# Two sums of convolution tap tables computed by GpSimd in six pieces instead of by VectorE in two instructions, in the first phase of a graph-network layer

## The chip, the cores and the metric

One core of one Trainium2 chip runs the kernel. The time is the device time of one execution in microseconds; the median of three runs of the kernel before is 1931.08 us. Five engines run beside each other and meet only at semaphores: TensorE (PE), VectorE (DVE), ScalarE (ACT), GpSimd (POOL) and SyncE (SP), which issues most DMA transfers.

## The reference

For 32 batches of 512 nodes with 256 features, h is the layer norm of x, cut off at zero. One graph layer is applied to h and its result is added to x. Cut to what matters:

```python
h = relu(layernorm(x))                       # (32, 512, 256)
c = relu(bn1(conv1d(h, conv1_w)))            # kernel width 1, 256 -> 256
c = bn2(conv1d(c, conv2_w, pad=8))           # kernel width 17
x_conv = relu(c + h)
s = h @ w_se.T + b_se
A = exp(-(sq_i + sq_j - 2 s s^T)) * adj
x_nmp = A @ relu(h @ w_msg.T + b_msg)
gates = GRU(concat(x_conv, x_nmp), h)        # w_ih, b_ih, w_hh, b_hh
out = x + gates
```

The 17 taps of `conv2_w` are what the changed sums read. The second convolution is not computed tap by tap: it is split by phase and by differences of its input into 27 smaller convolutions ("leaves") of 2 or 3 taps each, and their weights are sums and selections of the 17 taps.

## The kernel before

The work runs in two phases. `convolution_phase` computes the layer norm, the first convolution and the second one for four groups of eight batches, 27 leaves a group; `gate_phase` computes the rest, batch by batch. Matrix operands are split into a high f16 part and a rest, three products each.

The change lies in the opening of `convolution_phase`, ahead of the first product of leaf 0 (`pe_product`, L574). In it the first eight batches go through a hand-written pipeline, and each engine's order is the order of its program:

- SP loads x of the eight batches, `conv1_w`, and the tap tables: `even` (taps 0 to 7, in y_room), `odd` (taps 8 to 15, in spare) and the last tap, each table tap 512 f32 a partition.
- DVE runs `for i in range(G + 2)` (L1134). Turn i holds `dve_norm(i)` (L326 to L332: a reciprocal and four small two-input steps of 4 elements a partition, linked by semaphores; the last gives `ln_ready`), `dve_stats(i + 1)` (L301, L305, and L307, the variance that ACT's root waits for), and `dve_first_split(i - 2)` (L391, one input in PSUM). At i == 4 behind these stands the **pair sum** `pair = even + odd` (L1153, 128x4096), at i == 6 behind `tap_norm_diagonal` the **common sum** `gbc = pair[0::2] + pair[1::2]` (L1157, 128x2048). At i == 8 `tap_scale` and `dve_tap_sum(0)` (L687), the first reader of `gbc`, are ahead of the split.
- GpSimd (POOL): `pool_rows(j)` (L347) applies the layer norm to x in place, four instructions of 256 elements a batch, once `ln_ready` says that the batch's norm is done. In `j == 0` it also computes a bound for the first layer. Behind the eight batches stand `output_bound` (it waits for the tap scale) and two DMAs for a bias.
- PE: turn i transposes batch i - 1 (`pe_turn`, L364), which waits for all four row instructions of that batch and for the split of two batches before, and then multiplies batch i - 3 with `conv1_w` (`pe_conv1`, L442), which waits for the split of that batch and for ACT to have emptied the PSUM bank. At i == 7 a small matmul (L1335) spreads the norm that the tap scale is worked out from.
- ACT: turn i takes the square root for batch i (`act_root`, L312), copies batch i - 2 out of PSUM (L378, L380), squares a tap table in turns 2, 3 and 4 (L1001, for the norm of the taps), and writes y of batch i - 4 (`act_y_out`, L454). From turn 8 on it also makes the high parts of the first tap rows (`act_tap_high`, L705), which need `gbc` and the tap sum.

When y of all eight batches is written, DVE takes differences (L509) and the first product can start.

Of the kernel before, what the change touches and what calls it, by code (L numbers as in the profile page):

```python
# [29 lines left out]
ALU = mybir.AluOpType  # L30
# [173 lines left out]
def convolution_phase(nc, io, scratch, shared):  # L204
# [6 lines left out]
    with ctx:  # L211
# [34 lines left out]
        even, pair, odd, gbc, last_tap = halves["even"], halves["pair"], spare["odd"], spare["gbc"], spare["last"]  # L246
# [69 lines left out]
        def dve_norm(dve, j):  # L316

            dve.wait_ge(rt_ready, j + 1)
            wait(dve, hrow_ready, NB * (j - 1))
            k = [0]  # L320

            def step(ins):
                k[0] += 1
                ins.then_inc(ln_step, 1)
                dve.wait_ge(ln_step, LN_STEPS * j + k[0])
            step(nc.vector.reciprocal(r0[:, :], rt[:, :]))  # L326
            step(nc.vector.tensor_tensor(nt[:, :], r0[:, :], r0[:, :], ALU.mult))
            step(nc.vector.scalar_tensor_tensor(out=nt[:, :], in0=nt[:, :], scalar=-0.5, in1=ve[:, :],
                                                op0=ALU.mult, op1=ALU.mult))
            step(nc.vector.scalar_tensor_tensor(out=ln[j % 2][:, 0, :], in0=nt[:, :], scalar=1.5, in1=r0[:, :],  # L330
                                                op0=ALU.add, op1=ALU.mult))
            nc.vector.scalar_tensor_tensor(out=ln[j % 2][:, 1, :], in0=mv[:, :, 0], scalar=-1.0,  # L332
                                           in1=ln[j % 2][:, 0, :], op0=ALU.mult, op1=ALU.mult).then_inc(ln_ready, 1)
# [9 lines left out]
        def pool_rows(pool, j):  # L343

            pool.wait_ge(ln_ready, j + 1)
            for i in range(NB):
                nc.gpsimd.tensor_scalar(x_of(j)[:, i, :], x_of(j)[:, i, :], ln[j % 2][:, 0, i:i + 1], ln[j % 2][:, 1, i:i + 1],  # L347
                                        ALU.mult, ALU.add).then_inc(hrow_ready, 1)
# [110 lines left out]
        def pool_pads(pool, g, of):  # L459

            if g >= 2:
                for ob in range(KD):
                    pool.wait_ge(stored[ob], 16 * (g - 1))
            for w in (0, EW - 1):
                last = nc.gpsimd.memset(ys[g % 2][:, of, :, :, w * QB:(w + 1) * QB], 0.0)
            last.then_inc(pad_ready, 1)
# [258 lines left out]
        def sp_tap_load(sp, leaf):  # L725
# [7 lines left out]
        gbc_ready, scales_ready, conv1_ready = sem("gbc_ready"), sem("scales_ready"), sem("conv1_ready")  # L733
# [24 lines left out]
        s = {n: sem(n) for n in ("pool_step bn_ready bn_inverse cbound_ready cb_out cb_in ones_ready vec_in mb_in raw1_in raw2_in0 raw2_in1 raw2_in2 id_in dve_step "  # L758
                                 "act_step veps_ready root_ready w1_scaled norm_ready diag_ready row_ready "
                                 "turned w1_high w1_rest pairs_ready squared w2_summed w2_rooted wdiag_ready norm_spread w2_scaled").split()}  # L760
# [111 lines left out]
        def _(pool):  # L872
# [11 lines left out]
            def plink(ins):  # L884

                pool_steps[0] += 1
                ins.then_inc(s["pool_step"], 1)
                pool.wait_ge(s["pool_step"], pool_steps[0])
# [4 lines left out]
            def batch_norm_roots():  # L893
                pool.wait_ge(s["vec_in"], 16)
                plink(nc.gpsimd.tensor_scalar(veps[:, :, :], vt[:, :, 3, :], EPS, None, ALU.add))
                nc.gpsimd.tensor_copy(work[:, :, :], veps[:, :, :]).then_inc(s["veps_ready"], 1)
# [13 lines left out]
            def first_layer_bound():  # L910
                pool.wait_ge(s["id_in"], 16)
                pool.wait_ge(s["norm_ready"], 1)
                plink(nc.gpsimd.tensor_tensor(bound[:, :], small["norm"][:, :], small["w1inv"][:, :], ALU.mult))
                plink(nc.gpsimd.tensor_scalar(t1[:, :], bn[:, 0, :], 0.0, None, ALU.max))
                plink(nc.gpsimd.tensor_scalar(t2[:, :], bn[:, 0, :], -1.0, 0.0, ALU.mult, ALU.max))
                plink(nc.gpsimd.tensor_tensor(t1[:, :], t1[:, :], t2[:, :], ALU.add))
                plink(nc.gpsimd.tensor_scalar(bound[:, :], bound[:, :], 16.25, None, ALU.mult))
                plink(nc.gpsimd.tensor_tensor(bound[:, :], bound[:, :], t1[:, :], ALU.mult))
                plink(nc.gpsimd.tensor_scalar(t1[:, :], veps[:, 0, :], 0.0, None, ALU.max))
                plink(nc.gpsimd.tensor_scalar(t2[:, :], veps[:, 0, :], -1.0, 0.0, ALU.mult, ALU.max))  # L920
                plink(nc.gpsimd.tensor_tensor(t1[:, :], t1[:, :], t2[:, :], ALU.add))
                plink(nc.gpsimd.tensor_tensor(bound[:, :], bound[:, :], t1[:, :], ALU.add))
                for ob in range(KD):
                    nc.gpsimd.tensor_scalar(diag[ob][:, :], ident[:, :], bound[:, ob:ob + 1], None, ALU.mult)\
                        .then_inc(s["diag_ready"], 1)

            def output_bound():
                pool.wait_ge(s["w2_scaled"], 1)
                pool.wait_ge(s["bn_ready"], 1)
                plink(nc.gpsimd.tensor_scalar(t1[:, :], bn[:, 1, :], 0.0, None, ALU.max))  # L930
                plink(nc.gpsimd.tensor_scalar(t2[:, :], bn[:, 1, :], -1.0, 0.0, ALU.mult, ALU.max))
                plink(nc.gpsimd.tensor_tensor(t1[:, :], t1[:, :], t2[:, :], ALU.add))
                plink(nc.gpsimd.tensor_scalar(small["cbound"][:, :], t1[:, :], w2big[:, 0:1], None, ALU.mult))
                plink(nc.gpsimd.tensor_scalar(t1[:, :], conv2_bias[:, :], 0.0, None, ALU.max))
                plink(nc.gpsimd.tensor_scalar(t2[:, :], conv2_bias[:, :], -1.0, 0.0, ALU.mult, ALU.max))
                plink(nc.gpsimd.tensor_tensor(t1[:, :], t1[:, :], t2[:, :], ALU.add))
                cb = small["cbound"][:, :]
                plink(nc.gpsimd.tensor_scalar(cb, cb, ymax[:, 0:1], 6.0 * P, ALU.mult, ALU.mult))
                plink(nc.gpsimd.tensor_tensor(cb, cb, t1[:, :], ALU.add))
                nc.gpsimd.tensor_scalar(cb, cb, 16.25, None, ALU.add).then_inc(s["cbound_ready"], 1)  # L940

            pool_pads(pool, 0, slice(0, HB))
            batch_norm_roots()
            batch_norm_scales()
            for j in range(G):
                pool_rows(pool, j)
                if j == 0:
                    first_layer_bound()
            output_bound()
            for c in range(2):  # L950
                pool.dma_start(gw["msg_bias"][:, c, :], io["b_msg"].partition_broadcast(P)).then_inc(s["mb_in"], 16)
# [110 lines left out]
        def _(dve):  # L1062
            v = nc.vector
# [49 lines left out]
            def first_layer_rests():  # L1113
                for u in range(KD):
                    dve.wait_ge(s["w1_high"], u + 1)
                    v.tensor_tensor(w1l[:, :, u * P:(u + 1) * P], wt_bank[u][:, 0:KD, :], w1h[:, :, u * P:(u + 1) * P],
                                    ALU.subtract).then_inc(s["w1_rest"], 1)
# [16 lines left out]
            for i in range(G + 2):  # L1134
                if i < G:
                    dve_norm(dve, i)
                if i + 1 < G:
                    dve_stats(dve, i + 1)
                if i == 0:
                    first_layer_rests()  # L1140
                if i == 5:
                    tap_sum_of_squares()
                if i == G:
                    tap_scale()
                    dve_tap_sum(dve, 0)
                if i >= 2:
                    dve_first_split(dve, i - 2)
                if i == 2:
                    first_layer_scales()
                if i == 4:  # L1150
                    for k in range(2):
                        dve.wait_ge(s[f"raw2_in{k}"], 16)
                    v.tensor_tensor(pair[:, :, :], even[:, :, :], odd[:, :, :], ALU.add).then_inc(s["pairs_ready"], 1)  # L1153
                if i == 6:
                    tap_norm_diagonal()
                    dve.wait_ge(s["pairs_ready"], 1)
                    v.tensor_tensor(gbc[:, :, :], pair[:, 0::2, :], pair[:, 1::2, :], ALU.add).then_inc(gbc_ready, 1)  # L1157
            for p in range(2):
                dve_tap_rest(dve, p)
            for leaf in range(3):  # L1160
# [870 lines left out]
```

## Time and profile before

| what | value |
|---|---|
| median of 3 runs | 1931.08 us (1929.5 to 1931.26) |
| the profiled execution | 1929.1 us, span 1927.3 us |
| instructions | 27271 |
| PE busy | 1858.5 us, 96% of the span |
| DVE busy | 1567.2 us, 81% |
| ACT busy | 1043.5 us, 54% |
| POOL busy | 294.9 us, 15% |
| DMA | 224.85 MB, mean 117 GB/s |

The busy shares are means over the whole span. Which engine holds up the others in a given stretch is read from the idle time ahead of an instruction and from what ended it, shown in square brackets in the timeline. Times in timelines are from the start of the span.

### The profile page before, as it was taken

Reading aid. Unit: us, or ns where it says so; the run is one execution under the profiler, and the core shown is the slowest. Engines: PE = TensorE matmul, PEld = TensorE weight load, DVE = VectorE, ACT = ScalarE, POOL = GpSimd, SP = SyncE. Lnnn points to the kernel's source line nnn. Section 1 sums busy time; section 2 is a strip of 40 time slices with the busy share of each in tenths; the row PEclk is TensorE's granted clock in tenths of the full one; section 3 lists DMA queues with packets and bytes.
Section 4 is the critical chain, followed back from the end, with each engine's and each line's share of the span. In section 5 each row is a group of like instructions: output and inputs, shape, how many; then the busy total and the mean of one; then the engine's idle time right before and its main releaser. Section 6 shows DMA issues by size and latency. Waiting matters only on the chain.

```text
span 1927.3 us, 27271 instructions
## 1 busy us (share of the span) xinstructions
PE 1858.5 (96%) x8996; PEld 911.0 (47%) x8996; DVE 1567.2 (81%) x2073; ACT 1043.5 (54%) x1425; POOL 294.9 (15%) x283
## 2 busy tenths in 40 slices
PE   4889999999999999989999999999999999999997
PEld 2334444444444444534454545455454545545453
DVE  7799988787878689858888888888888888888884
ACT  6647864475448413555555555555555555555552
POOL 4100000000000000012222131222212131221212
PEclk9999999999999999989999999999999999999999
DMA  6333336443634473374363544535353443536341
GB/s 241 102 120 142 126 121 224 137 134 135 223 122 141 139 204 106 102 189 85 70 127 66 107 89 87 109 76 120 65 117 79 99 97 78 118 68 124 70 88 22
DMA packets 264634, 224.85 MB, mean 117 GB/s; under 512 B 142213, under 2 KB 224922, under 8 KB 264314
## 3 DMA queue, kind: packets, MB, share of 16 engines
q1 hardware_dynamic: 249258, 194.26, 40.7%
q10 hardware_dynamic: 14848, 29.36, 4.2%
q0 software_dynamic: 464, 0.40, 0.2%
q8 instruction: 37, 0.61, 0.1%
q14 instruction: 27, 0.22, 0.0%
HBM read 157.39 MB, written 66.59 MB: 116 GB/s over the span
## 4 chain that ended last, share of the span: by engine, by line
PE 55%; DVE 0%; ACT 0%; POOL 0%; POOLq 0%; issue 0%; DVEq 0%; ACTq 0%
PE pg L1884 38%; PE px L1935 9%; PE pu L1912 4%; PE pu L1902 2%; PE pu L1925 2%; POOL al L1553 0%; DVE mg L1776 0%; POOLq L1389 0%; ACT L1636 0%; ACT ah L1641 0%; DVE mg L1773 0%; ACT lin_right L1623 0%; ACT sf L1620 0%; ACT sf L1619 0%; DVE nn L1717 0%
## 5 line engine op out<-in xcount | busy, mean ns | idle before, releaser
L574 PE MATMUL kpair<-chs,wring 128*128 128x512 f16 x1984 | 603.2, 381 | 11.9 <-DVE work_room L615 6.9
L574 PE MATMUL kpair<-cls,wring 128*128 128x512 f16 x992 | 377.1, 380 | 0.0
L574 PEld LDWEIGHTS kpair<-chs,wring 128*128 128x128 f16 x1984 | 192.8, 97 | 248.9 <-issue 15.1
L1553 POOL TENSOR_TENSOR al<-ex,ah 128x512 f16<-128x512 f32 x128 | 163.7, 1279 | 699.3 <-ACT ah L1641 699.3
L1884 PE MATMUL pg<-nh,y_room 128*128 128x512 f16 x768 | 259.8, 379 | 0.1
L1884 PE MATMUL pg<-ch,y_room 128*128 128x512 f16 x768 | 259.8, 379 | 0.0
L488 ACT ACTIVATE chs<-work_room 128x1048 f16<-128x1048 f32 (+1 forms) x104 | 112.1, 1078 | 253.5 <-PE kpair L574 206.4
L1788 DVE SCALAR_TENSOR_TENSOR ex<-ex,mask_t 128x512 f32<-128x512 f32 x128 | 138.0, 1078 | 49.4 <-ACT ex L1636 45.2
L1641 ACT ACTIVATE ah<-ex 128x512 f16<-128x512 f32 x128 | 80.6, 630 | 174.7 <-DVE ex L1788 171.0
L574 PEld LDWEIGHTS kpair<-cls,wring 128*128 128x128 f16 x992 | 96.7, 98 | 114.9 <-issue 2.6
L1884 PE MATMUL pg<-cl,y_room 128*128 128x512 f16 x384 | 145.5, 379 | 0.0
L1884 PE MATMUL pg<-nl,y_room 128*128 128x512 f16 x384 | 145.5, 379 | 0.0
L494 DVE TENSOR_TENSOR cls<-work_room,chs 128x1048 f16<-128x1048 f32 (+1 forms) x104 | 129.6, 1246 | 17.8 <-ACT chs L488 17.8
L1561 POOL TENSOR_TENSOR out_t<-turned,out_t 128x512 f32<-128x512 f32 x64 | 96.6, 1510 | 252.5 <-DVE turned L1740 252.5
L1884 PE MATMUL pg<-spare,y_room 128*128 128x512 f16 x559 | 133.7, 379 | 0.0
L1884 PE MATMUL pg<-hh,y_room 128*128 128x512 f16 x384 | 127.3, 379 | 0.0
L509 DVE TENSOR_TENSOR work_room<-work_room 128x1048 f32<-128x1048 f32 (+2 forms) x88 | 118.5, 1346 | 0.3
L1884 PEld LDWEIGHTS pg<-nh,y_room 128*128 128x128 f16 x768 | 75.1, 98 | 91.2 <-DVE nl L1704 0.8
L1884 PEld LDWEIGHTS pg<-ch,y_room 128*128 128x128 f16 x768 | 75.1, 98 | 87.2 <-DVE cl L1804 0.4
L1935 PE MATMUL px<-ah,mh 128*128 128x512 f16 x256 | 98.9, 386 | 2.6 <-POOL al L1553 2.6
L1608 ACT ACTIVATE zg<-pg,gate_bias,gate_half 128x512 f32<-128x512 f32 x64 | 49.6, 775 | 91.3 <-PE pg L1884 91.3
L1935 PE MATMUL px<-al,mh 128*128 128x512 f16 x256 | 98.2, 384 | 0.0
(290 smaller groups left out, 3231.4 us busy)
## 6 DMA issues: line engine op xcount, KB each, us to landing
wring<-tap_scratch SPq DMA_DIRECT2D x57, 512.0 KB, 3.5
wring<-tap_scratch SPq DMA_DIRECT2D x24, 768.0 KB, 4.3
conv_scratch<-y_room ACTq DMA_DIRECT2D x8, 2048.0 KB, 11.7
spare<-h_scratch SPq DMA_DIRECT2D x32, 512.0 KB, 4.9
spare<-in_adj SPq DMA_DIRECT2D x64, 256.0 KB, 6.4
out_t<-in_x SPq DMA_DIRECT2D x128, 128.0 KB, 3.0
xc_t<-conv_scratch SPq DMA_DIRECT2D x32, 512.0 KB, 8.5
adj_t<-in_adj SPq DMA_DIRECT2D x64, 256.0 KB, 7.0
```

The lines of the kernel that those rows point to most:

```text
L488: nc.scalar.activation(chs[:, leaf % XRING, :, leaf_span(p)], source(leaf), ACT.Copy).then_inc(ch_ready, 1)
L494: nc.vector.tensor_tensor(cls[:, leaf % XRING, :, n], source(leaf), chs[:, leaf % XRING, :, n], ALU.subtract)\
L509: nc.vector.tensor_tensor(out, a, b, ALU.subtract).then_inc(diff_ready, 1)
L574: last = nc.tensor.matmul(kp[(2 * leaf + ob) % KRING][:, :, :], w[:, t, k, ob * P:(ob + 1) * P], x[:, :, k, t * QB:(t + E) * QB], start=(i ...
L1553: nc.gpsimd.tensor_tensor(al[m % 2][:, :], ex[m % 2][:, :], ah[m % 2][:, :], ALU.subtract)\
L1561: nc.gpsimd.tensor_tensor(t, turned[f][:, :].rearrange("p (b r) -> p b r", r=SQ), t, ALU.add)\
L1608: A(zg[f][:, :], pg[BANK[k]][:, :], ACT.Tanh, bias=gate_bias[:, 2 + f:3 + f], scale=gate_half[:, 2 + f:3 + f]).then_inc(act_gate, 1)
L1641: A(ah[m % 2][:, :], ex[m % 2][:, :], ACT.Copy).then_inc(ah_ready, 1)
L1788: v.scalar_tensor_tensor(out=ex[m % 2][:, :], in0=ex[m % 2][:, :], scalar=float(2 ** A_TOP), in1=mask_t[:, m, :], op0=ALU.mult, op1=ALU.mu ...
L1884: last = mm(bank, w, t, start=(j == 0), stop=(j == len(steps) - 1))
L1912: last = mm(pu[1 + m // 2][:, (m % 2) * D:(m % 2 + 1) * D], h, w, start=(j == 0), stop=(j == len(steps) - 1))
L1935: last = mm(px[c][:, :], w[:, m, cols], t[m % 2][:, :], start=(m == 0 and j == 0), stop=(m == NB - 1 and j == 2))
```

## The change

VectorE's two sums go. GpSimd gets them as six additions of 128x1024 f32 (two taps of 512 each): two pieces of the pair sum behind the rows of batch 3, two behind the rows of batch 4, and the two pieces of the common sum behind the rows of batch 5. The waits for the two tables move to GpSimd; the semaphore for the pairs counts to 4 there, and `gbc_ready` is incremented by the last piece, as it was by the sum. No table changes its place, and no DMA is added or moved.

```diff
@@ block.gpsimd
+            def pair_sums(half):
+
+                pool.wait_ge(s[f"raw2_in{0}"], 16)
+                pool.wait_ge(s[f"raw2_in{1}"], 16)
+                for a in range(4 * half, 4 * half + 4, 2):
+                    nc.gpsimd.tensor_tensor(pair[:, a:a + 2, :], even[:, a:a + 2, :], odd[:, a:a + 2, :], ALU.add)\
+                        .then_inc(s["pairs_ready"], 1)
+
+            def common_sums():
+
+                pool.wait_ge(s["pairs_ready"], 4)
+                nc.gpsimd.tensor_tensor(gbc[:, 0:2, :], pair[:, 0:4:2, :], pair[:, 1:4:2, :], ALU.add)
+                nc.gpsimd.tensor_tensor(gbc[:, 2:4, :], pair[:, 4:8:2, :], pair[:, 5:8:2, :], ALU.add).then_inc(gbc_ready, 1)
...
                 pool_rows(pool, j)
                 if j == 0:
                     first_layer_bound()
+                if j in (3, 4):
+                    pair_sums(j - 3)
+                if j == 5:
+                    common_sums()
@@ block.vector
                 if i == 2:
                     first_layer_scales()
-                if i == 4:
-                    for k in range(2):
-                        dve.wait_ge(s[f"raw2_in{k}"], 16)
-                    v.tensor_tensor(pair[:, :, :], even[:, :, :], odd[:, :, :], ALU.add).then_inc(s["pairs_ready"], 1)
                 if i == 6:
                     tap_norm_diagonal()
-                    dve.wait_ge(s["pairs_ready"], 1)
-                    v.tensor_tensor(gbc[:, :, :], pair[:, 0::2, :], pair[:, 1::2, :], ALU.add).then_inc(gbc_ready, 1)
```

## Rows read from the trace of the kernel before

**Rows 1.** Busy time by stretch: start:end, length, busy time and instructions, PEclk.
```profile
0.00:72.70 72.70, 37.80 (x170) 21.00 (x170) 52.22 (x159) 51.62 (x65) 28.17 (x72) 0.95 0.54 186
72.70:845.00 772.30, 752.21 (x3564) 352.00 (x3564) 643.15 (x841) 409.33 (x506) 7.66 (x19) 0.99 0.44 146
845.00:1927.30 1082.30, 1068.50 (x5263) 537.98 (x5263) 871.86 (x1075) 582.53 (x855) 259.06 (x192) 0.99 0.45 91
```

**Rows 2.** Timeline of DVE and ACT: start us, us, instruction, [idle before <- releaser].
```profile
26.54 3.63 ACT L1001 ACTIVATE work_room<-spare 128x4096 f32<-128x4096 f32 x1
...
31.36 0.16 DVE L327 TENSOR_TENSOR nt<-r 128x4 f32<-128x4 f32 x1
...
34.76 0.22 ACT L312 ACTIVATE rt<-ve 128x4 f32<-128x4 f32 x1
...
35.45 4.41 DVE L1153 TENSOR_TENSOR y_room<-y_room,spare 128x4096 f32<-128x4096 f32 x1
...
42.61 0.42 DVE L307 TENSOR_SCALAR ve<-mv 128x4 f32<-128x4 f32 x1
...
43.06 0.21 ACT L312 ACTIVATE rt<-ve 128x4 f32<-128x4 f32 x1 [4.05 <-DVE ve L307]
...
48.61 2.28 DVE L1157 TENSOR_TENSOR spare<-y_room 128x2048 f32<-128x2048 f32 x1
```

**Rows 3.** Timeline of POOL: the rows of batches 3, 5 and 6.
```profile
27.92 2.17 POOL L347 TENSOR_SCALAR work_room<-work_room,ln 128x256 f32<-128x256 f32 x4 [3.92 <-DVE ln L332]
...
40.83 2.18 POOL L347 TENSOR_SCALAR work_room<-work_room,ln 128x256 f32<-128x256 f32 x4 [6.44 <-DVE ln L332]
45.18 2.18 POOL L347 TENSOR_SCALAR work_room<-work_room,ln 128x256 f32<-128x256 f32 x4 [2.17 <-DVE ln L332]
```

**Rows 4.** Timeline of ACT, PE and DVE, 47 to 73 us: the end of the first stretch.
```profile
47.41 0.21 ACT L312 ACTIVATE rt<-ve 128x4 f32<-128x4 f32 x1
...
49.33 2.34 ACT L454 ACTIVATE y_room<-c1p,conv_bias,conv_scale 128x512 f32<-128x512 f32 x2
...
50.81 0.38 PE L442 MATMUL c1p<-chs,w1h 128*128 128x512 f16 x1
...
53.40 0.38 PE L1335 MATMUL kpair<-wring 128*128 128x128 f32 x2
...
56.54 1.15 ACT L705 ACTIVATE wring<-tap_sum,w2scale 128x1024 f16<-128x1024 f32 x1 [0.89 <-DVE tap_sum L687]
...
72.74 0.61 PE L574 MATMUL kpair<-chs,wring 128*128 128x512 f16 x1 [4.05 <-DVE cls L494]
```

**Rows 5.** GpSimd's two-input additions by line: duration ns min/median/max, first and last start.
```profile
L1553 POOL TENSOR_TENSOR al<-ex,ah x128: 1147/1243/1477, 846.3 to 1889.9; 128x512 f16<-128x512 f32 x128
L1561 POOL TENSOR_TENSOR out_t<-turned,out_t x64: 1279/1306/1738, 878.6 to 1920.9; 128x512 f32<-128x512 f32 x64
L918 POOL TENSOR_TENSOR bound<-bound,poolwork x1: 197/197/197, 17.0 to 17.0; 128x2 f32<-128x2 f32 x1
```

**Rows 6.** Timeline, 19 to 23 us: DVE's small steps beside GpSimd's rows.
```profile
19.65 2.19 POOL L347 TENSOR_SCALAR side<-side,ln 128x256 f32<-128x256 f32 x4
19.77 0.44 DVE L328 SCALAR_TENSOR_TENSOR nt<-nt,ve 128x4 f32<-128x4 f32 x1
...
20.24 0.16 DVE L330 SCALAR_TENSOR_TENSOR ln<-nt,r 128x4 f32<-128x4 f32 x1
20.44 0.33 DVE L332 SCALAR_TENSOR_TENSOR ln<-mv,ln 128x4 f32<-128x4 f32 x1
...
22.85 1.21 DVE L391 SCALAR_TENSOR_TENSOR cls<-turn_pair,chs 128x1024 f16<-128x1024 f32 x1
```

**Rows 7.** Timeline, 1412 to 1417 us, in the gate phase: two-input instructions of both.
```profile
1412.49 0.68 DVE L1788 SCALAR_TENSOR_TENSOR ex<-ex,mask_t 128x512 f32<-128x512 f32 x1
...
1415.04 1.74 POOL L1561 TENSOR_TENSOR out_t<-turned,out_t 128x512 f32<-128x512 f32 x1
1415.55 1.77 DVE L1788 SCALAR_TENSOR_TENSOR ex<-ex,mask_t 128x512 f32<-128x512 f32 x1
```

## What the change is predicted to do

> **What bounds the kernel now.** I read the table of stretches first: it splits the span at 72.70 us, where the first convolution product starts. Behind that point TensorE is busy 752.21 of 772.30 us and 1068.50 of 1082.30 us; before it, 37.80 of 72.70 us [rows 1]. Whatever delays the first product delays the end by as much, and work taken off VectorE later would be worth nothing. The change lies wholly in the first stretch, so I went on with its timeline, engine by engine.
>
> There DVE and ACT hand eight batches to each other. The pair sum at 35.45 takes 4.41 us; `dve_norm` of batch 5 stands behind it; its rows on GpSimd start at 40.83, the variance of batch 6 (L307) is written at 42.61 to 43.03, and ACT, which takes its work strictly in order, sat idle for 4.05 us for it before the square root of batch 6 [rows 2, 3]. From 43.06 on ACT sets the pace to the end of the phase, with little idle time: root of batch 7 at 47.41, third y output at 49.33, first tap part at 56.54 (0.89 idle), and behind the last y outputs the first product at 72.74, for which PE waited 4.05 us [rows 4]. The second sum, 2.28 us at 48.61 [rows 2], lies while ACT is busy, so its removal alone is worth nothing; its place in the gap goes to the norm of batch 7, which is not late now.
>
> **What the change removes.** Two DVE instructions, 4.41 and 2.28 us. If nothing took their place, the 4.05 us of ACT's idle time would be the gain: about 1925.1 us in the profiled execution. No DMA is moved. GpSimd's waits for the two tables cost nothing, since its first piece comes after 30.1 us and ACT has been squaring the second table since 26.54 (the DVE wait that is removed was nothing either).
>
> **What it adds.** Six GpSimd additions of 128x1024 f32 with two SBUF inputs. No row has that shape. The nearest are 128x512: 1147 ns at least with an f16 input and output, and 1279 ns at least all in f32, with one operand strided [rows 5]. A 128x2 addition takes 197 ns, so the launch is part of each. Bounds for a piece: 2 x 1.147 - 0.197 = 2.10 us below, 2 x 1.738 = 3.48 us above, the longest f32 one, which holds a wait for DVE. I take 2 x 1.147 = 2.29 us: contiguous like ours, and the launch counted twice makes up for f32 traffic; 2 x 1.279 = 2.56 is the upper end of the forecast's own range. The Trainium skill, GPSIMD Engine Reference, section Elementwise — side-by-side cycle accounting, has 4497 ns for 2048 f32 elements; half of it, an estimate by that page, is 2.25 us, and the sum would be 0.2 us less by it.
>
> Six pieces are 13.7 us, and GpSimd's own rows (4 instructions, 2.17 us per batch [rows 3]) stand behind them in its queue: rows 4 behind two pieces, rows 5 behind four, rows 6 behind all six. Behind those rows wait the transposes on TensorE.
>
> **The second price: DVE stops too.** The layer norm's small steps are held up by GpSimd. The rows of batch 1 run from 19.65 as four instructions of 0.55 us, so they change at 20.20 and 20.75. DVE's L328 starts at 19.77 and takes 0.44 instead of 0.16: it ends at 20.21. L330 at 20.24 passes in 0.16. L332 at 20.44 takes 0.33: it ends at 20.77 [rows 6]. L307 at 42.61 ends with the rows of batch 5, at 43.03 against 43.01 [rows 2, 3]. An instruction with one input in PSUM (L391) takes 1.21 us beside GpSimd [rows 6]. In the gate phase L1788 with two SBUF inputs takes 0.68 us alone, but 1.77 when it starts at 1415.55 within a GpSimd addition that ends at 1416.78, so 0.54 us behind its end [rows 7]. So L327, L328, L330 and L332 with two SBUF inputs, and L307, wait for the running GpSimd instruction, whatever its length; one further small step passes at the change. With pieces of 2.29 us each norm loses the rest of one piece and nearly all of the next. If no step passed at a change, each of the three norms would end about 0.2 us later: 0.6 us in the sum.
>
> The Trainium skill says this too, and speaks against the change: SBUF — State Buffer, section Who interferes with whom, has whichever of the two starts first hold the shared pair for its whole instruction, the other fully blocked. By that rule taken strictly L330 could not have passed inside the second row instruction. The trace let it pass, so here the rule is too strict by one step; by it alone the sum would be 0.6 us more.
>
> **The walk** (profiled execution; before in brackets). Small hops as now: 0.1 us from norm to rows.
> Rows 3 end at 30.09. Pieces to 32.4 and 34.7. L327 of batch 4 (31.36 [rows 2]) is held to 32.4, L328 passes, L330 is held to 34.7, L332 ends at 34.9. Rows 4: 35.0 to 37.2. Variance 5 is held to 37.2, so ACT's root of batch 5 comes at 37.3 (34.76 [rows 2], when ACT had only just come free), and its h output 3 and y output 1 behind it end 2.5 us later than now, at 41.6.
> DVE: split 2 to 38.4, norm 5: L327 at 38.5 held to 39.5, L330 held to 41.8, end 42.05 (40.7). Pieces 37.2 to 41.8. Rows 5: 42.15 to 44.3 (43.0). Variance 6 at 44.3, root 6 at 44.4 (43.06): 1.3 us late, though 4.41 us are gone.
> Two common sums 44.35 to 48.95. Split 3 44.4 to 45.6; norm 6: L327 at 45.8 held to 46.65, L330 held to 48.95, end 49.2 (45.1). Rows 6: 49.3 to 51.5 (47.4). Variance 7 is held to 51.5, so root 7 on ACT comes at 51.5 instead of 47.41: **4.1 us late**. From there ACT goes as in [rows 4]: h output 5, y output 3 at 53.4 (49.33), and conv1 of batch 4, 1.48 us behind its start, at 54.9 (50.81); turn 6, which waits for split 4, is done by 53.9. The norm row comes at 57.5 (53.40), the first tap part at 60.6 (56.54), the last y output and the first product 4.1 us late each. Norm 7 (no sum in front of it, GpSimd idle) and rows 7 gain 2 us of that back and it helps nobody, as the norm row comes later. Everything from 56.54 on is moved whole; GpSimd's output bound, its two DMAs and SP's bounds transfer too, as they wait for the tap scale.
>
> Sum: ACT's 4.05 us of idle time go, and it falls behind by 2.5 us at root 5, 2.8 more at root 6 and 2.8 more at root 7: 8.1 - 4.05 = +4.1 us on 1929.1. The profiled execution stands 2.0 us under the median of 1931.08, so the forecast there is 1931.08 + 4.1 = 1935.2 us.
>
> The forecast's own range: six pieces at 2.10 make it 1.1 less (+3.0), at 2.56 it is 1.6 more (+5.7), no step passing at a change adds 0.6; TensorE's longer pauses may lower its granted clock for some matmuls of conv1 (it did now: 0.95 mean in the first stretch [rows 1]), worth 0 to 0.9. So +3.0 to +7, 1934 to 1938.
>
> **Rivals.**
> A, **GpSimd's queue alone**: two-input additions don't hold DVE back. Rows 6 then end at 30.1 + 3 x 2.17 + 6 x 2.29 = 50.3 and turn 6 is done at 51.5, and conv1 of batch 4 at 51.5 against 50.81 [rows 4]: about +0.6, 1931.7. For it: no row shows a piece beside the norm's steps. Against: rows 7 show that pair of kinds.
> B, **the other side, faster**: a piece costs what single-input rows do and holds nobody. 0.543 us for 256 elements, of which 0.197 launch, gives 1.37 ns an element, 1.6 us a piece. Rows 6 end at 30.1 + 6.5 + 9.6 = 46.2, before now's 47.4, and ACT's 4.05 us mostly come back: -3.7, 1927.4. Below some 2.0 us a piece and without a hold the change begins to gain. Against: 1147 ns at least for 512 two-input elements in 128 records.
> C, **slow pieces**: 3.04 us each, held up by DVE or by f32 on three sides, which is twice the middle between L1561's median of 1306 ns and its maximum of 1738 [rows 5]: 6 x 0.75 = 4.5 more, +8.6, 1939.7; all at 3.48 would be +11.2. For it: DVE has more short steps beside the pieces than beside these. Against: the minimum of 1279.
> D, that the sums are late for their readers (the first tap sum): they end at 48.95, their reader starts at 55.20 now. No price, and I give it nothing.
>
> **How the numbers follow.** Forecast 0.58, A 0.20, B 0.07, C 0.15. A measurement of this kernel can tell about 0.2%, 3.9 us. The forecast at +4.1 sits just over that: some 0.36 of its 0.58 count as slower, 0.22 as no difference. Slower: 0.36 + C 0.15 = 0.51. Same: 0.22 + A 0.20 = 0.42. Faster: B, 0.07. The range leaves out B and most of C: from A less run spread, 1930.8, to 1938.8.
>
> **What would show it.** Right: pieces near 2.3 us at 30.1, 37.2 and 44.3; L327 and L330 of batches 4, 5, 6 with up to 2 us each instead of 0.16; ACT idle for about 2.3, 2.8 and 2.8 us before roots 5, 6 and 7 instead of 4.05 once; first product near 76.8. Wrong: L327 to L332 short beside the pieces (A or B); pieces at 1.6 or 3 us (B, C); or the first product moved without the end moving alike.

## The result and the profile after

The changed kernel takes 1934.03 us (median of 20 runs) against 1929.86 us before (20 runs): a ratio of 1.0020, 95% interval 1.0014 to 1.0027, so 2.7 to 5.2 us slower. The forecast was +4.1 us on 1931.08, the median of three runs, so 1935.2; the twenty runs put the kernel before 1.2 us lower. The profiled execution has a span of 1932.1 us, against 1927.3.

Timeline of the changed kernel, the four engines' instructions that answer to [rows 2 to 4] (start us, us, instruction, idle time before and who ended it):

```profile
27.15 2.18 POOL L347 TENSOR_SCALAR work_room<-work_room,ln 128x256 f32<-128x256 f32 x4 [3.93 <-DVE ln L332]
29.29 4.68 POOL L947 TENSOR_TENSOR y_room<-y_room,spare 128x1024 f32<-128x1024 f32 x2
34.49 2.17 POOL L347 TENSOR_SCALAR work_room<-work_room,ln 128x256 f32<-128x256 f32 x4 [0.51 <-DVE ln L332]
36.63 4.69 POOL L947 TENSOR_TENSOR y_room<-y_room,spare 128x1024 f32<-128x1024 f32 x2
41.83 2.18 POOL L347 TENSOR_SCALAR work_room<-work_room,ln 128x256 f32<-128x256 f32 x4 [0.51 <-DVE ln L332]
43.97 2.35 POOL L953 TENSOR_TENSOR spare<-y_room 128x1024 f32<-128x1024 f32 x1
46.28 2.37 POOL L954 TENSOR_TENSOR spare<-y_room 128x1024 f32<-128x1024 f32 x1
49.16 2.18 POOL L347 TENSOR_SCALAR work_room<-work_room,ln 128x256 f32<-128x256 f32 x4 [0.52 <-DVE ln L332]
...
30.59 1.08 DVE L327 TENSOR_TENSOR nt<-r 128x4 f32<-128x4 f32 x1
31.70 2.29 DVE L328 SCALAR_TENSOR_TENSOR nt<-nt,ve 128x4 f32<-128x4 f32 x1
34.03 0.16 DVE L330 SCALAR_TENSOR_TENSOR ln<-nt,r 128x4 f32<-128x4 f32 x1
34.22 0.16 DVE L332 SCALAR_TENSOR_TENSOR ln<-mv,ln 128x4 f32<-128x4 f32 x1
...
36.26 0.42 DVE L307 TENSOR_SCALAR ve<-mv 128x4 f32<-128x4 f32 x1
...
45.33 1.01 DVE L327 TENSOR_TENSOR nt<-r 128x4 f32<-128x4 f32 x1
...
46.37 2.29 DVE L328 SCALAR_TENSOR_TENSOR nt<-nt,ve 128x4 f32<-128x4 f32 x1
...
36.72 0.21 ACT L312 ACTIVATE rt<-ve 128x4 f32<-128x4 f32 x1 [2.50 <-DVE ve L307]
...
44.06 0.21 ACT L312 ACTIVATE rt<-ve 128x4 f32<-128x4 f32 x1 [3.11 <-DVE ve L307]
...
51.39 0.20 ACT L312 ACTIVATE rt<-ve 128x4 f32<-128x4 f32 x1 [3.03 <-DVE ve L307]
...
60.46 1.15 ACT L705 ACTIVATE wring<-tap_sum,w2scale 128x1024 f16<-128x1024 f32 x1 [0.87 <-DVE tap_sum L687]
...
76.25 0.61 PE L574 MATMUL kpair<-chs,wring 128*128 128x512 f16 x1 [3.98 <-DVE cls L494]
```

How to read it: a step of four elements a partition, L328, lasts 2.29 us, as long as the GpSimd addition beside it (2.34 us each, L947). It does no more work than the 0.16 us it takes alone; it stands and waits. ACT's one stall of 4.05 us [rows 2] has become three, 2.50, 3.11 and 3.03 us, each ahead of the root (L312) of the next batch.

The two executions don't start their pipeline at the same moment: the rows of batch 3 on GpSimd start at 27.92 us before [rows 3] and at 27.15 after, since the small load of `vec` (`in_norms`), which GpSimd's first instruction waits for, had landed 0.8 us sooner (L895 starts at 9.00 and 8.22). So all kernels are compared below by times counted from that event, the first GpSimd instruction behind the norm of batch 3. To root 7 on ACT it is 47.41 - 27.92 = 19.49 us before [rows 3, 4] and 51.39 - 27.15 = 24.24 us after: 4.75 us more. To the first product it is 72.74 - 27.92 = 44.82 and 76.25 - 27.15 = 49.10: 4.28 us more. From the first product to the end of the span it is 1854.6 us before and 1855.9 after, and between 1854.5 and 1857.3 in the experiments, with no order that follows their first phases; I take that for spread from run to run.

One caution on this way of counting. The six kernels with additions on GpSimd have the event at 26.64 to 27.15 us, the four without at 27.72 to 28.52. With one profile of each it can't be said whether that is chance. If it isn't, counting from the event makes the kernels with additions look 0.8 to 1.3 us slower against the kernel before than they are: from the start of the span the changed kernel's first product is 3.51 us later, not 4.28. The run times decide.

### The profile page after: what moved, and what is told of

Same layout as the page of the kernel before. It is cut to its first block, busy times and chain, and to the rows that moved or that the text cites. A ratio compares the mean times of both kernels' runs of the same rounds, so it can differ in the third digit from the quotient of the medians.

```text
span 1932.1 us, 27276 instructions
## 1 busy us (share of the span) xinstructions
PE 1859.3 (96%) x8996; PEld 910.7 (47%) x8996; DVE 1569.8 (81%) x2071; ACT 1043.4 (54%) x1425; POOL 308.9 (16%) x289
## 4 chain that ended last, share of the span: by engine, by line
PE 55%; DVE 1%; ACT 0%; POOL 0%; issue 0%; POOLq 0%; DVEq 0%; ACTq 0%
PE pg L1896 38%; PE px L1947 9%; PE pu L1924 4%; PE pu L1914 2%; PE pu L1937 2%; POOL al L1565 0%; DVE ex L1800 0%; ACT ex L1648 0%; DVE mg L1788 0%; ACT ah L1653 0%; POOLq L1401 0%; ACT L1648 0%; DVE mg L1785 0%; ACT lin_right L1635 0%; ACT sf L1632 0%
```

## The experiments

The theories. **Hold**: GpSimd's additions keep DVE's short two-input steps waiting. **Queue**: the additions only delay the rows behind them on GpSimd. **Slot**: what a sum stands beside decides, not how much work there is. The results in one table (us from the event named above; the ratio is that of the run times to those of the kernel before, with its 95% interval):

| kernel | to root 7 | to first tap part (L705) | to first product | ratio |
|---|---|---|---|---|
| before | 19.49 | 28.62 | 44.82 | 1 |
| after | 24.24 | 33.31 | 49.10 | 1.0020 (1.0014 to 1.0027) |
| e1_no_sums | 15.10 | 24.18 | 41.21 | 0.9976 (0.9967 to 0.9985) |
| e2_write_only | 19.39 | 28.52 | 43.65 | 0.9997 (0.9988 to 1.0006) |
| e3_pair_only | 21.26 | 32.37 | 49.40 | 1.0014 (1.0005 to 1.0023) |
| e4_common_only | 22.47 | 31.55 | 48.59 | 1.0009 (1.0000 to 1.0018) |
| e5_short | 24.43 | 33.50 | 49.60 | 1.0021 (1.0012 to 1.0030) |
| e6_after_norm | 16.93 | 29.54 | 46.57 | 0.9993 (0.9984 to 1.0002) |
| e7_one_tap | 15.76 | 25.70 | 41.59 | 0.9982 (0.9973 to 0.9991) |
| e8_late_vector | 15.67 | 27.76 | 42.91 | 0.9992 (0.9983 to 1.0001) |

**1. How much room is there?** Both sums are left out, on both engines; two memsets at the very start stand in for their outputs:

```diff
-                if i == 4:
...
-                    v.tensor_tensor(pair[:, :, :], even[:, :, :], odd[:, :, :], ALU.add)...
...
-                    v.tensor_tensor(gbc[:, :, :], pair[:, 0::2, :], pair[:, 1::2, :], ALU.add)...
...
             pool_pads(pool, 0, slice(0, HB))
+            nc.gpsimd.memset(pair[:, :, :], 0.0)
+            nc.gpsimd.memset(gbc[:, :, :], 0.0).then_inc(gbc_ready, 1)
```

> Both sums are left out of both engines (two memsets on GpSimd at the very start stand in for their outputs). The measure in the profile is the time from the rows of batch 3 on GpSimd (L347, 27.92 before, 27.15 after) to ACT's square root of batch 7 (47.41 and 51.39): 19.5 us before, 24.2 us after. Theory (DVE's 4.41 us are paid by ACT's 4.05 us idle time, the 2.28 us by nobody): 15.5 us here, the run 4.0 us under the kernel before. Rival (another engine would take the room): 17 us or more, the run less than 2.5 us under the kernel before.

Measured: 15.10 us to root 7, the run 0.9976 of before, so 2.9 to 6.4 us under it. The 4.41 us on DVE cost about what ACT's idle time said (4.39 us to root 7, 4.05 us idle). The timeline of this kernel also shows what DVE has to spare late in the pipeline:

```profile
42.82 0.20 ACT L312 ACTIVATE rt<-ve 128x4 f32<-128x4 f32 x1
...
49.17 0.29 DVE L1108 TENSOR_REDUCE w2big<-kpair 128x1 f32<-128x128 f32 x1 [2.99 <-PE kpair L1331]
...
51.90 1.15 ACT L705 ACTIVATE wring<-tap_sum,w2scale 128x1024 f16<-128x1024 f32 x1 [0.85 <-DVE tap_sum L687]
```

Root 7 comes with no idle time before it, so ACT is now its own limit there.

This kernel also gives the account of the changed one. There L327 and L328 take 1.08 and 2.29 us in the norms of batches 4 and 5 and 1.01 and 2.29 in that of batch 6, where each takes 0.16 without additions: 3.05, 3.05 and 2.98 us more, 9.1 us in all. From 15.10 us here to 24.24 there it is 9.14. So the longer steps are the whole way from the kernel without sums to the changed one, and less the 4.39 us that the removed sums give back, they are the 4.75.

Later on DVE stands idle for 2.99 us ahead of the tap scale. That is the slot that experiments 7 and 8 use.

**2. Hold or queue?** The same places on GpSimd, filled with instructions that write and don't read; both sums are left out:

```diff
-                    nc.gpsimd.tensor_tensor(pair[:, a:a + 2, :], even[:, a:a + 2, :], odd[:, a:a + 2, :], ALU.add)\
+                    if a:
+                        pool.wait_ge(s["pairs_ready"], a // 2)
+                    nc.gpsimd.memset(pair[:, 0:5, :] if a % 4 == 0 else pair[:, 3:8, :], 0.0)\
...
-                nc.gpsimd.tensor_tensor(gbc[:, 0:2, :], pair[:, 0:4:2, :], pair[:, 1:4:2, :], ALU.add)
-                nc.gpsimd.tensor_tensor(gbc[:, 2:4, :], pair[:, 4:8:2, :], pair[:, 5:8:2, :], ALU.add)...
+                nc.gpsimd.memset(pair[:, 0:5, :], 0.0)
+                nc.gpsimd.memset(gbc[:, :, :], 0.0)...
```

> The six additions are replaced by six GpSimd memsets in the same places, of 2560 elements (the last 2048), so about 2 us each by the 205 ns of a 128-element and 152 ns of a 64-element memset; the sums are left out. GpSimd's queue stays as long, but its instructions read nothing from SBUF. Theory (DVE's two-input steps wait for GpSimd's reads, by the skill's rule): L327 and L328 fall back to 0.16 us, rows 3 to root 7 falls from 24.2 to about 16 us, and the run is 0 to 1 us over the kernel before. Rival (any busy GpSimd instruction, or its queue alone, makes the loss): L327 and L328 stay at 1 to 2.3 us or the run stays 3 us and more over the kernel before.

```profile
30.64 4.52 POOL L949 MEMSET y_room<- 128x2560 f32 x2
35.14 2.18 POOL L347 TENSOR_SCALAR work_room<-work_room,ln 128x256 f32<-128x256 f32 x4
...
30.30 2.59 DVE L307 TENSOR_SCALAR ve<-mv 128x4 f32<-128x4 f32 x1
...
33.38 0.16 DVE L327 TENSOR_TENSOR nt<-r 128x4 f32<-128x4 f32 x1
33.58 0.16 DVE L328 SCALAR_TENSOR_TENSOR nt<-nt,ve 128x4 f32<-128x4 f32 x1
...
32.93 0.20 ACT L312 ACTIVATE rt<-ve 128x4 f32<-128x4 f32 x1 [2.06 <-DVE ve L307]
...
42.19 1.29 ACT L454 ACTIVATE y_room<-c1p,conv_bias,conv_scale 128x512 f32<-128x512 f32 x1 [1.28 <-PE c1p L442]
...
47.91 0.20 ACT L312 ACTIVATE rt<-ve 128x4 f32<-128x4 f32 x1 [0.19 <-DVE ve L307]
```

The queue is nearly as long (2.26 us a memset against 2.34 us an addition), and L327 and L328 run in 0.16 us in the middle of the second one. The run is level with the kernel before, 0.9997, and 4.9 us of the way to root 7 are gone against the kernel after. So the two-input steps are held by additions, which read, and not by memsets, which only write.

That doesn't make the memsets free. The kernel to compare with is the one of experiment 1, without sums: against it root 7 comes 4.29 us later here (19.39 against 15.10) and the median run takes 4.1 us more (1929.22 against 1925.10). My number for root 7, 16 us, left that out. The rows show where it arises. L307, a tensor_scalar of four elements, started at 30.30 while the last row instruction ran, didn't get through at the change to the first memset, and took 2.59 us, until that memset was over; ACT stood idle for 2.06 us for it. L307 of batches 6 and 7 took 1.16 and 1.47 us beside memsets. And ACT waited 1.28 us for a conv1 whose twelve matmuls ran at 0.58 to 0.63 us each. In the changed kernel L307 takes 0.42 to 0.43 us for these batches, so this is a price of the memsets and not a share of its 9.14 us.

Reading isn't all that is shared, then; with one kind of DVE instruction a GpSimd instruction that only writes collides too. The Trainium skill, SBUF — State Buffer, section Who interferes with whom, has both halves: two SBUF inputs collide with a GpSimd instruction that reads, and tensor_scalar in its two-port mode with any. The trace agrees with the first half, with 0.16 us for L327 and L328 beside memsets, and the 2.59 us of L307 fit the second; in which mode L307 runs no row shows.

**3 and 4. Which half costs what?** Only the pair sum on GpSimd, the common sum back on DVE; then only the common sum on GpSimd:

```diff
# e3_pair_only, against the changed kernel
-                if j == 5:
-                    common_sums()
...
                 if i == 6:
                     tap_norm_diagonal()
+                    dve.wait_ge(s["pairs_ready"], 4)
+                    v.tensor_tensor(gbc[:, :, :], pair[:, 0::2, :], pair[:, 1::2, :], ALU.add)...
# e4_common_only, against the changed kernel
-                pool.wait_ge(s["pairs_ready"], 4)
+                pool.wait_ge(s["pairs_ready"], 1)
...
-                if j in (3, 4):
-                    pair_sums(j - 3)
...
+                if i == 4:
...
+                    v.tensor_tensor(pair[:, :, :], even[:, :, :], odd[:, :, :], ALU.add)...
```

> Only the pair sum is on GpSimd (four pieces), the common sum is back on VectorE where it was. Theory: the pair pieces cost two norms (batches 4 and 5) 3.1 us each and give back the 4.05 us, rows 3 to root 7 is 21.3 us, the run 1.8 us over the kernel before, and the common sum on VectorE stays hidden. Rival (the loss is made by GpSimd's queue in front of the rows of batch 6): with two pieces fewer the run is not slower than the kernel before.

> Only the common sum is on GpSimd (two pieces behind the rows of batch 5), the pair sum is on VectorE as before. Theory: nothing is gained, since the common sum was hidden on VectorE, and one norm is held by both pieces: rows 3 to root 7 is 22.5 us, the run 3.0 us over the kernel before; with the pair-only run it adds up to the change's loss. Rival (taking 2.28 us off VectorE helps, or the pieces hide): no slower than the kernel before.

To root 7 they need 21.26 and 22.47 us, as expected to 0.04 us. The extra times, 1.77 and 2.98 us, add up to the change's 4.75. So moving the common sum is 2.98 of the 4.75 us. On DVE it was as good as free: it stands behind root 7, and from root 7 to L705 it takes 9.13 us with it (the kernel before) and 9.08 without it (both here, on GpSimd, and in experiment 1). The run times, +1.0 to +4.4 us and 0 to +3.5 us, are not enough to order the two. One thing in the pair-only kernel I had not counted: from root 7 to the first tap part it takes 11.11 us there, against 9.13 before. Its timeline on PE, and behind it that of the kernel before in the same stretch:

```profile
47.40 0.58 PE L442 MATMUL c1p<-chs,w1h 128*128 128x512 f16 x1 [1.08 <-ACT y_room L454]
47.77 0.63 PE L442 MATMUL c1p<-cls,w1h 128*128 128x512 f16 x1
...
52.04 0.63 PE L442 MATMUL c1p<-chs,w1l 128*128 128x512 f16 x1
52.47 1.38 PE L364 MATMUL turn_pair<-ident,work_room 128*128 128x128 f32 x8
53.68 0.38 PE L442 MATMUL c1p<-chs,w1h 128*128 128x512 f16 x1
```

```profile
46.50 0.58 PE L442 MATMUL c1p<-chs,w1h 128*128 128x512 f16 x1 [0.65 <-ACT y_room L454]
...
48.42 0.38 PE L442 MATMUL c1p<-chs,w1l 128*128 128x512 f16 x1
...
49.93 1.04 PE L364 MATMUL turn_pair<-ident,work_room 128*128 128x128 f32 x8
```

All twelve matmuls of conv1 of batch 3 take 0.58 to 0.63 us, the lower of the two clock levels (1.2 GHz; the granted clock is 0.50 from 47.4 to 52.6 us), where the kernel before had 0.38 us for the last seven of them. From the first of them to the first of batch 4 it takes 6.28 us (47.40 to 53.68) against 4.31 (46.50 to 50.81 [rows 4]): 1.97 us, which is all that the way from root 7 to L705 is longer by. ACT waits 1.20 us for them.

**5. Do shorter pieces help?** Twelve of one tap for six of two:

```diff
-                for a in range(4 * half, 4 * half + 4, 2):
-                    nc.gpsimd.tensor_tensor(pair[:, a:a + 2, :], even[:, a:a + 2, :], odd[:, a:a + 2, :], ALU.add)\
+                for a in range(4 * half, 4 * half + 4):
+                    nc.gpsimd.tensor_tensor(pair[:, a:a + 1, :], even[:, a:a + 1, :], odd[:, a:a + 1, :], ALU.add)\
...
-                pool.wait_ge(s["pairs_ready"], 4)
-                nc.gpsimd.tensor_tensor(gbc[:, 0:2, :], ...)
-                nc.gpsimd.tensor_tensor(gbc[:, 2:4, :], ...).then_inc(gbc_ready, 1)
+                pool.wait_ge(s["pairs_ready"], 8)
+                for a in range(4):
+                    last = nc.gpsimd.tensor_tensor(gbc[:, a:a + 1, :], pair[:, 2 * a:2 * a + 1, :], pair[:, 2 * a + 1:2 * a + 2, :], ALU.add)
+                last.then_inc(gbc_ready, 1)
```

> The changed kernel with twelve pieces of one tap (512 elements) instead of six of two taps; GpSimd's time is the same but for six launches. If one held step of the norm passes at each change of GpSimd instruction (the skill's rule as the trace after shows it), the four two-input steps use up four short pieces instead of two long ones: the norm ends no earlier, L327 is held up to 1.1 us and L328, L330, L332 for about 1.15 us each, and rows 3 to root 7 stays at 24.2 us (24 to 25). Rival (the length of a piece makes the hold, shorter pieces halve it): rows 3 to root 7 falls to 21 us, the run is near the kernel before.

```profile
29.16 4.96 POOL L947 TENSOR_TENSOR y_room<-y_room,spare 128x512 f32<-128x512 f32 x4
...
30.45 1.22 DVE L327 TENSOR_TENSOR nt<-r 128x4 f32<-128x4 f32 x1
31.71 1.20 DVE L328 SCALAR_TENSOR_TENSOR nt<-nt,ve 128x4 f32<-128x4 f32 x1
32.94 1.20 DVE L330 SCALAR_TENSOR_TENSOR ln<-nt,r 128x4 f32<-128x4 f32 x1
34.17 0.16 DVE L332 SCALAR_TENSOR_TENSOR ln<-mv,ln 128x4 f32<-128x4 f32 x1
```

No: 24.43 us, ratio 1.0021. Each change of GpSimd instruction lets one waiting step through and the next step of the chain waits for the next piece, three held steps of 1.2 us in place of one of 1.1 and one of 2.3. With two pieces and with four the chain ends just behind GpSimd's row of additions (29.16 + 4.96 = 34.12, L332 runs at 34.17). The norm has four such steps and its first comes 1.3 us behind the start of the additions, so by the same reading a cut into six or more would let it end earlier; no run tried that.

**6. The same work in another place.** One piece of two taps (`pair_sums` is cut to that) ahead of the rows of batches 3 to 6, behind the wait for the batch's norm; common sum on DVE:

```diff
-                for a in range(4 * half, 4 * half + 4, 2):
+                for a in (2 * half,):
...
             for j in range(G):
+                if 3 <= j < 7:
+                    pool.wait_ge(ln_ready, j + 1)
+                    pair_sums(j - 3)
                 pool_rows(pool, j)
```

> Only the pair sum is on GpSimd, its four two-tap pieces stand one each ahead of the rows of batches 3 to 6, behind the wait for that batch's norm; the common sum is on VectorE at its old place. The same GpSimd work, but no piece runs while a norm's steps do. Theory (the place of a piece against the norm's steps decides): L327 to L332 are held only by row instructions (0.5 us each), rows 3 to root 7 is about 18 us, the run 1 to 2 us under the kernel before and 3 us under the pair-only run. Rival (GpSimd's load in itself costs): rows 3 to root 7 is over 20 us, the run not under the kernel before.

The event is here the first piece, at 26.77 us. Root 7 follows 16.93 us later, 4.3 us sooner than in the pair-only kernel with the same four additions, and the run is level with the kernel before (0.9984 to 1.0002) rather than slower. Theory slot holds. The expected gain of 1 to 2 us is not there, though: the 2.6 us that root 7 has over the kernel before are lost again, and in the profiled execution the first product comes 1.75 us later than there (0.60 from the start of the span). The rows of this kernel show where part of it goes; the common sum on DVE and the rows of batch 6 now meet, the latter take 4.28 instead of 2.18 us, and ACT waits for the transposes behind them:

```profile
43.61 4.28 POOL L347 TENSOR_SCALAR work_room<-work_room,ln 128x256 f32<-128x256 f32 x4
...
44.91 2.56 DVE L1170 TENSOR_TENSOR spare<-y_room 128x2048 f32<-128x2048 f32 x1
...
49.08 1.02 ACT L378 ACTIVATE chs<-turn_pair 128x1024 f16<-128x1024 f32 x1 [1.17 <-PE turn_pair L364]
```

The hold works in the other direction too: a single row instruction of 0.55 us, started at 45.31 inside DVE's sum, takes 2.58 us and ends at 47.89, behind the sum's end at 47.47. The kernel also has 23 conv1 matmuls at the lower clock in the stretch from 34 us on, against 12 before, and between root 7 and L705 ACT waits 1.07 us for two of them (0.24 and 0.83). The way from root 7 to L705 is 3.48 us longer than before (12.61 against 9.13); these waits are 2.2 us of it, and no run separates the two causes.

**7. Pieces that fit the gap.** GpSimd is idle between the end of the rows and the next norm's first two-input step for about 1.3 us; a piece of one tap fits. Half of the pair sum goes there, the other half and the common sum into DVE's late slot:

```diff
                 pool_rows(pool, j)
+                if 3 <= j < 7:
+                    pair_sum(j - 3)
...
                 if i == 6:
                     tap_norm_diagonal()
+                    v.tensor_tensor(pair[:, 4:8, :], even[:, 4:8, :], odd[:, 4:8, :], ALU.add)...
+                    dve.wait_ge(s["pairs_ready"], 5)
+                    v.tensor_tensor(gbc[:, :, :], pair[:, 0::2, :], pair[:, 1::2, :], ALU.add)...
```

> GpSimd makes half of the pair sum, four pieces of one tap (about 1.2 us), one behind the rows of each of batches 3 to 6, where it is idle and the next norm has not begun; VectorE makes the other half (2.2 us) and the common sum in turn 6, behind the last variance, where the kernel without sums leaves it about 3 us idle ahead of the tap scale. Theory: rows 3 to root 7 is 15.5 to 16 us as without the sums, the first tap part on ACT (L705) comes 1.6 us later than without the sums, the run 2.4 us under the kernel before. Rival (the late VectorE sums give the gain back, or the pieces still hold the norms): the run is within 1 us of the kernel before.

```profile
26.96 2.18 POOL L347 TENSOR_SCALAR work_room<-work_room,ln 128x256 f32<-128x256 f32 x4 [3.93 <-DVE ln L332]
29.10 1.26 POOL L946 TENSOR_TENSOR y_room<-y_room,spare 128x512 f32<-128x512 f32 x1
...
30.40 0.16 DVE L327 TENSOR_TENSOR nt<-r 128x4 f32<-128x4 f32 x1
...
43.41 2.28 DVE L1169 TENSOR_TENSOR y_room<-y_room,spare 128x2048 f32<-128x2048 f32 x1
45.72 2.29 DVE L1171 TENSOR_TENSOR spare<-y_room 128x2048 f32<-128x2048 f32 x1
...
52.66 1.15 ACT L705 ACTIVATE wring<-tap_sum,w2scale 128x1024 f16<-128x1024 f32 x1 [1.75 <-DVE tap_sum L687]
```

The piece ends at 30.36 and L327 starts at 30.40: no step is held. This kernel beats the kernel before and with it the changed one: 1926.89 us against 1930.44 us (median of the kernel before beside it), ratio 0.9982, 0.9973 to 0.9991. The price of the late sums shows in the last line: ACT waits 1.75 us for the tap sum, 0.89 before [rows 4], so L705 is 1.5 us behind the kernel without sums (1.6 expected).

**8. Is GpSimd needed at all?** Both sums on DVE in turn 6:

```diff
-                if i == 4:
-                    v.tensor_tensor(pair[:, :, :], even[:, :, :], odd[:, :, :], ALU.add)...
                 if i == 6:
                     tap_norm_diagonal()
+                    v.tensor_tensor(pair[:, :, :], even[:, :, :], odd[:, :, :], ALU.add)...
```

> No GpSimd at all: both sums on VectorE, the pair sum moved from turn 4 to turn 6, right ahead of the common sum. Theory: ACT's 4.05 us of idle time go, but 6.7 us of sums meet 3 us of idle time on VectorE, so 3.7 us come back ahead of the tap scale: rows 3 to root 7 is 15.5 us, L705 comes 0.5 us earlier than in the kernel before, the run 0 to 1 us under it. Rival (the early stall is all that counts): the run is 3 to 4 us under the kernel before.

```profile
44.62 4.41 DVE L1154 TENSOR_TENSOR y_room<-y_room,spare 128x4096 f32<-128x4096 f32 x1
49.06 2.29 DVE L1156 TENSOR_TENSOR spare<-y_room 128x2048 f32<-128x2048 f32 x1
...
56.01 1.15 ACT L705 ACTIVATE wring<-tap_sum,w2scale 128x1024 f16<-128x1024 f32 x1 [3.88 <-DVE tap_sum L687]
```

15.67 us to root 7, but 3.88 us of waiting for the tap sum: the stall has moved from in front of root 6 to in front of L705, which is 0.86 us earlier than before (0.5 expected). The run is 0.9992, 0.9983 to 1.0001: a gain of up to 3.3 us or none. The profile says 1.9 us to the first product. So the late place alone is worth 1.6 us by the medians (1928.80 against 1930.44), if anything. The one-tap kernel of experiment 7 is 1.9 us faster than this one by the medians (the means differ by 1.8 us, 0.5 to 3.0 at 95%), and its L705 comes 2.1 us earlier. That is what half of the pair sum on GpSimd brings when it is in nobody's way.

## Why the prediction was right, and where not

- **What bounds**: right. The change is felt in the time of the first product (4.28 us later from the common event, 3.51 from the start of the span; the runs say 2.7 to 5.2).
- **The removed sums**: right, tried by itself: without both sums the run gains 2.9 to 6.4 us; the forecast said 4.05. That the common sum was hidden on DVE was borne out twice: the way from root 7 to L705 gets only 0.05 us shorter without it, in e1 and in e4.
- **A piece's time**: 2.29 us assumed from twice the shortest 512-element addition; measured 2.34 us. The estimate of 2.25 us by the Trainium skill, GPSIMD Engine Reference, section Elementwise — side-by-side cycle accounting, is a little low here.
- **The hold**: right in kind, and the cause: L327 and L328 are 9.1 us longer in all, and the changed kernel is 9.14 us behind e1 at root 7. The queue is not what delays the rows: GpSimd stood idle for 0.51 to 0.52 us for the norm ahead of each of rows 4, 5 and 6. In e2 the same places filled with writes leave these steps at 0.16 us. Rival A (the queue alone, +0.6 us) would have been seen as L327 and L328 at 0.16 us, and they were at 1.08 and 2.29. Rivals B and C fall with the piece's time. D has no part: the common sum ends at 48.65 us and its first reader, L687, starts at 59.12.
- **One step passes at a change**: wrong. I took it from L330 in [rows 6]; beside the additions L327 is held to the first change, L328 at once to the second, and L330 and L332 run behind it, in all three norms and again in e5 with four pieces. The strict reading of the rule in the Trainium skill, SBUF — State Buffer, section Who interferes with whom, which I had valued at 0.6 us more, holds beside additions. The forecast's root 7 (51.5, 23.6 us from the event) was 0.65 us too early, nearly all by that. Beside the shorter row instructions one step does pass, in [rows 6] and in e6.
- **The end of the phase moved whole**: nearly. 4.75 us at root 7 are 4.69 at L705 and 4.28 at the first product. The last 0.4 us comes back where ACT waited 0.88 us for a conv1 at the lower clock before and waits 0.35 us now.
- **How near the number came**: +4.1 us forecast and +4.17 by the medians is nearer than the working deserves. In the profiled executions the span grew by 4.8 us: against the forecast root 7 came 0.65 us later, 0.47 us of that way came back before the first product, the event was 0.8 us earlier, and the stretch behind the first product was 1.3 us longer. Only the first of these had a price in the forecast. The mechanism is right; that the last half microsecond fits is luck. The forecast stood at the bound of what I took to be measurable (0.2%, 3.9 us); with 20 runs of each kernel, 2.7 to 5.2 us is clear of zero.

## What to carry to other kernels

Work that leaves VectorE for GpSimd does not leave VectorE's way. Here each of the norm's steps with two SBUF inputs that met a GpSimd addition waited for it to end, though it has four elements and takes 0.16 us alone, and a chain of such linked steps waited again at the next addition. Cutting the GpSimd work into half as long pieces did not help (24.43 against 24.24 us to root 7). Putting each piece where VectorE has one-input or PSUM work did, and with the rest of the sums moved late on VectorE it turned +4 us into -3.5 us. Before moving work off an engine, look whether it costs anything where it is: 2.98 of the 4.75 us came from moving a sum that had been free. And price a placeholder against the kernel without the work: the memsets of experiment 2 looked free beside the kernel before and cost 4.3 us beside the one without sums.

## What the runs showed that I had not expected

A GpSimd instruction that only writes held a tensor_scalar of four elements for 2.59 us (1.16 and 1.47 us in two later batches), and left two-input steps at 0.16 to 0.20 us (e2).

A VectorE sum holds GpSimd the same way: a row instruction of 0.55 us that started inside it took 2.58 us and ended behind the sum, and the four took 4.28 us (e6).

TensorE's granted clock moved the first tap part by 1.97 us in the pair-only kernel, though up to root 7 that kernel went as expected. From 34 us on the kernel before has 12 conv1 matmuls at 0.57 to 0.63 us (the lower level, 1.2 GHz), the changed one 14, the pair-only kernel 31. Nearly all of these come behind pauses of PE of 2.5 to 4.2 us. In the pair-only kernel a group of seven follows pauses of only 1.6 and 1.7 us, while before and after such a pause of 1.7 us is followed by none. How many slow matmuls there are differs from kernel to kernel, and I did not find what sets it.
